# Order of GpSimd's work in an attention stage: scatters of the dispatch table ahead of, or behind, the normalising product

**Profile.** One profiled execution on the slowest core, in us unless ns is written; L12 is line 12 of the kernel. 1 busy time (PEld: TensorE's weight loads), 2 busy tenths in 40 slices (PEclk: granted clock), 3 DMA queues, 4 the chain that ended last, 5 costly groups with the idle time before them and its releaser, 6 DMA issues. The chain is left out here.

```text
span 5558.2 us, 101177 instructions
## 1 busy us (share of the span) xinstructions
PE 5396.9 (97%) x32816; PEld 4523.4 (81%) x32816; DVE 3933.2 (71%) x7327; ACT 2588.5 (47%) x3753; POOL 3006.6 (54%) x2620
## 2 busy tenths in 40 slices
PE   8999989999999999998999999999999999999999
PEld 7888866666666666666999999999999999999886
DVE  7777767777777777776666666666666666766656
ACT  2222223333334333333666666666666666666510
POOL 1222212565555555311777777777777777777514
PEclk9999999999999999999999999999999999999999
DMA  6555454444444444343667677777787667776648
GB/s 220 179 179 179 173 162 130 116 132 122 122 131 124 133 115 130 114 131 107 132 119 150 134 144 157 135 151 171 171 211 171 134 129 162 133 157 112 158 170 289
DMA packets 475980, 832.20 MB, mean 150 GB/s; under 512 B 56212, under 2 KB 157317, under 8 KB 473134
## 3 DMA queue, kind: packets, MB, share of 16 engines
q1 hardware_dynamic: 334894, 538.05, 30.4%
q0 software_dynamic: 140928, 292.13, 29.4%
HBM read 499.54 MB, written 330.47 MB: 149 GB/s over the span
## 5 line engine op out<-in xcount | busy, mean ns | idle before, releaser
L1701 POOL DMA_INDIRECT mid_base<-e_rows,e_ox x556 | 1168.0, 2101 | 370.9 <-POOL e_ox L1696 200.2
L1812 DVE TENSOR_TENSOR e_wgu_lo<-e_wgu,e_wgu_hi 128x2048 fp32r<-128x2048 f32 x278 | 637.4, 2293 | 804.9 <-ACT e_wgu_hi L1735 692.7
L1689 POOL DMA_INDIRECT e_xg<-mid_xn,e_ix x556 | 619.2, 1114 | 338.7 <-POOL e_ix L1686 228.7
L1748 ACT CAST e_xT_hi<-e_ps_t 128x512 fp32r<-128x512 f32 x556 | 299.2, 590 | 951.1 <-PE e_ps_t L1878 951.1
L1025 POOL DMA_INDIRECT mid_ids<-b_pairs,b_cell x512 | 612.9, 1197 | 148.9 <-issue 147.9
L1891 PE MATMUL e_ps_g<-e_xT_hi,e_wgu_hi 128*128 128x256 f32 x2224 | 652.3, 293 | 1.7 <-issue 1.7
L1891 PE MATMUL e_ps_g<-e_xT_lo,e_wgu_hi 128*128 128x256 f32 x2224 | 629.4, 283 | 0.0
L1891 PE MATMUL e_ps_u<-e_xT_hi,e_wgu_lo 128*128 128x256 f32 x2224 | 629.4, 283 | 0.0
L1891 PE MATMUL e_ps_u<-e_xT_hi,e_wgu_hi 128*128 128x256 f32 x2224 | 629.4, 283 | 0.0
L1891 PE MATMUL e_ps_u<-e_xT_lo,e_wgu_hi 128*128 128x256 f32 x2224 | 629.4, 283 | 0.0
L1891 PE MATMUL e_ps_g<-e_xT_hi,e_wgu_lo 128*128 128x256 f32 x2224 | 629.2, 283 | 0.0
(11 more groups left out here) (283 smaller groups left out, 13343.2 us busy)
## 6 DMA issues: line engine op xcount, KB each, us to landing
b_xT_hi<-mid_xT_hi SPq DMA_DIRECT2D x32, 1024.0 KB
b_xT_lo<-mid_xT_lo SPq DMA_DIRECT2D x32, 1024.0 KB
mid_base<-b_x SPq DMA_DIRECT2D x32, 1024.0 KB
e_wgu<-in_gate_w SPq DMA_DIRECT2D x62, 512.0 KB
e_wgu<-in_up_w SPq DMA_DIRECT2D x62, 512.0 KB
e_wd<-in_down_w SPq DMA_DIRECT2D x62, 512.0 KB
ec_cell<-mid_base SPq DMA_DIRECT2D x88, 256.0 KB, 5.1
b_q<-mid_q_hi SPq DMA_DIRECT2D x84, 256.0 KB
```

Of the source, the lines that this page charges most:

```text
L1689: pool.indirect_dma_start(xg[s][:, i, :], None, t["xn"], bass.IndirectOffsetOnAxis(ap=ix[s][:, i:i + 1], axis=0))\
L1701: pool.indirect_dma_start(t[f"base{i}"], bass.IndirectOffsetOnAxis(ap=ox[s][:, i:i + 1], axis=0), rows[s][:, i, :], None, compute_op=ALU.a ...
L1748: act.copy(xT_hi[s][:, i * DC // 2 * RB:(i + 1) * DC // 2 * RB], ps_t[i][:, :]).then_inc(xT_hi_ready, 1)
L1812: dve.tensor_tensor(wgu_lo[s][:, :], wgu[s][:, :], wgu_hi[s][:, :].bitcast(F32), ALU.subtract)\
```

**Timings so far.**

| | us |
|---|---|
| median of 3 runs | 5558.9 (5558.85 to 5559.59) |
| the profiled execution's own time | 5559.95 |
| its span in the profile | 5558.2 |
| PE busy (TensorE matmul) | 5396.9 (97%) |
| DVE busy (VectorE) | 3933.2 (71%) |
| ACT busy (ScalarE) | 2588.5 (47%) |
| POOL busy (GpSimd) | 3006.6 (54%) |

**Computes.**

```python
def reference(x, ...):
    xn = _layernorm(x, axis=-1)
    return x + _L0_attn_ref(xn, ...) + _L0_ffn_ref(xn, ...)

# attention, per head
dots = jnp.einsum('bhid,bhjd->bhij', q, k) * d ** (-0.5)
dots = jnp.where(mask[None, None], mask_value, dots)
attn = jax.nn.softmax(dots, axis=-1)
out = jnp.einsum('bhij,bhjd->bhid', attn, v)
...
out = out @ W_out + b_out
out = jnp.fft.fft(jnp.fft.fft(out.astype(jnp.float32), axis=-1), axis=-2).real

# feed-forward part
shared = jax.nn.silu(xf @ sh_gate_w) * (xf @ sh_up_w) @ sh_down_w
topk_idx, w = _route(xf, router_w, e_bias)
order = jnp.argsort(topk_idx.reshape(-1), stable=True)
sorted_x = xf[order // K]
...
return (shared + routed).reshape(Bq, Tq, Cq)
```

**Modification.** In each unit's loop on GpSimd, `finish(u - 1)` moves from ahead of the scatters to behind them. Nothing else changes: the same instructions, the same semaphores.

```diff
             for u in range(NU):
                 mask_diagonal(u)
-                if u:
-                    finish(u - 1)
                 g, part = (u - 1) // GU_UNITS - 1, (u - 1) % GU_UNITS
                 if 0 <= g < NG:
                     for i in range(part * 4 * TOPK // GU_UNITS, (part + 1) * 4 * TOPK // GU_UNITS):
                         scatter(g, i)
+                if u:
+                    finish(u - 1)
             finish(NU - 1)
```

**Outcome.** The kernel now needs 3.3% more time.

| | us |
|---|---|
| median before (8 runs) | 5558.9 (5550.1 to 5560.6) |
| median after (8 runs) | 5742.7 (5733.8 to 5751.9) |
| ratio after / before | 1.0333, 95% interval 1.0322 to 1.0345 |
| span of the profiled execution after | 5753.9 |

A forecast was written before the change was run, and what follows sets the result against it. The prediction took TensorE's single stream of attention and shared expert to set the pace. Waits for xT of 117 us less some 15 us of backlog gave about +100 us: 5660 us, range 5605 to 5700.

The forecast's parts named there:

- the chain: Odd units: late GpSimd product, then SyncE's store, then xT's load, for which TensorE waits at the next unit; 117 us.
- Size of the wait: TensorE's wait for xT after odd units: 4.3 us in the three-past-tile unit, 5.4 in the one-past-tile unit; 24 x 4.9 = 117.
- the 7.9 us read from the traffic: Time from SyncE's issue of the xT load to the transfer's end, used to place the landing at 1247.3 and 1301.5.
- the move of the scatters taken as free: On GpSimd, about eleven scatters change places with one product; only who waits for the product was said to count.
- masks freed from the queue behind the scatters: Masks on GpSimd no longer queue behind scatters; no gain claimed, as their reader comes several slots later.
- a backlog of VectorE and ScalarE worked off in the pauses: Vector and scalar engines may catch up while TensorE waits for xT; some 15 us taken back, an estimate.
- The way to the other side that was named: Scatters fill GpSimd's wait for reciprocals and worked-off backlog covers xT's late landing: 5559 us; chance of same 0.08.

**Why the prediction had the direction and the chain right and the size wrong.**

**Main cause, confirmed.** The prediction said: GpSimd's late product delays SyncE's store of it, the store delays the load of xT, the shared expert's input, behind it in the same queue, and TensorE waits for xT at the head of every even unit. That is the main cause of the 184 us. With only the load of xT moved ahead of that store, the changed kernel took 5590 us instead of 5743; the kernel before took 5559, and the same exchange changed nothing there (5556 against 5560 beside it). So about 153 of the 184 us hang on that one position in SyncE's queue. In the trace of the changed kernel, 23 waits for xT make 110.5 us in the waits view; by the start times of the matmuls they cost 117 us.

**Size of the wait: the sum came out by luck, its parts did not.** 24 units x 4.9 = 117 us were forecast. The stream runs in units with no to three past key tiles. The waits were 3.7 us ahead of units without past tiles (forecast 4.3) and 6.4 ahead of units with two (forecast 5.4). Errors offset each other. The transfer took longer than the 7.9 us read from the traffic: from the first issue to TensorE's first matmul it was 9.6 us in the unit looked at and 10.6 in the mean, and the second half landed 9.2 us after its issue in the median. On the other side the scatters ran faster, 1.05 us each instead of 1.20. And the units themselves changed. In units with three past tiles TensorE needed xT 2.5 us later than before, as these units became longer; in units with one the need came 2.8 us sooner, but so did the end of the masks, by 2.9 us.

**Missed: the price of a pause.** The prediction counted the time TensorE stands still and nothing behind it. After a pause of 5 us the granted clock was 0.52 and 0.62 in the next two stretches of 4 us, so for most of them at the lower level of 1.2 GHz, and the matmuls started 0.43 us apart instead of 0.23. That is 2.2 us a unit with two past tiles and 0.8 with none: 36 us. With TensorE kept busy in the wait by matmuls of constants the clock stayed at 1.00, and the first slot lost 0.6 us instead of 2.2. The Trainium skill, in "TensorE: Matmul & The Clock Gate", section "What's actually happening", says that the throttled clock is the default state and activity releases it; the trace agrees, with 0.52 behind the pause, and 1.00 in the same place when there was none.

**The step that failed: the move of the scatters taken as free.** The prediction said that what counts on GpSimd is who waits for the product, since the engine has idle time, and that masks freed from the queue behind the scatters gain nothing. But a run of ten or eleven scatters without a break hurts the other engines: towards its end TensorE's signals reach VectorE and ScalarE 1.5 to 5.4 us late by the trace, about 3 in the median, and TensorE then waits for VectorE. TensorE works through a unit in 12 slots. Before, the run began at the product and ended in the first slots of the next unit; the change moved its end into the late slots of the same unit. So 80 us in slots 1 to 6 of units with one and two past tiles were gained, and 119 us were lost in slots 7 to 11. The forecast had 15 us for a backlog of VectorE and ScalarE worked off in the pauses, a gain with another cause, and nothing for the loss; the net is a loss of 39 us by the traces, and of some 30 by the kernel at 5590 us.

That it is the run and not the late product was shown by two kernels with one more, useless product in the middle of the run. With it, and xT ahead of the store, the kernel with the late product took 5478 us; the kernel before, otherwise unchanged, took 5488. Both are over 1% below the kernel before, which took 5548 beside them, and their traces have no late signal.

**Forecast against sum.** 117 (waits) - 15 = about 100 us forecast. Found: 117 (waits for xT) + 36 (first slots at the low clock) + 119 (slots 7 to 11) - 80 (slots 1 to 6) = 192 us in the profiled pair, 184 in the timed medians. The time lay 43 us above the range of 5605 to 5700, which allowed for the size of the wait and not for a cost of its own behind each wait, nor for the scatters' effect on others.

**The way to the other side that was named**, a time near 5559 because scatters fill GpSimd's former wait for the reciprocals, did not come: GpSimd did use that wait (its idle time ahead of the product, for the reciprocals, fell from 466.5 to 115.2 us), but GpSimd was not what TensorE waited for.

**Open.** Why a long run of scatters delays TensorE's signals was not found, nor whether the break helps or the 1 us by which it holds the later scatters back. Nor is it known why filling TensorE's pauses also cut the loss in slots 7 to 11 (52 us instead of 119).

**What to carry to other kernels.**

When an operation moves to a later place, follow its result through the in-order queues: the transfer that suffers here needs nothing of the product and merely stands behind its store. Price a wait of TensorE with what the granted clock costs after it, and take as a warning any other engine whose wait the trace ends with "remote" while another issues a long run of small DMAs; an operation in the middle of the run is quickly tried. An engine with idle time is not free to reorder if its work disturbs others.

**What the runs showed of the hardware that was not expected.**

- Ten or eleven indirect DMAs of 128 small rows in one unbroken run on GpSimd, 1.05 to 1.2 us each: while the sixth to the tenth ran, semaphores that TensorE sends came 1.5 to 5.4 us late by the trace. VectorE's waits of that kind were 76.9 us before (54.0 + 22.9), 155.8 after, and none when one elementwise operation of 1.05 us stood behind the fifth scatter. Adding 50.7 us of GpSimd work made the kernel before 60 us faster, 1.1%.
- A product of GpSimd that ran into VectorE's two-input sum took 2.47 us instead of 1.29, and the small VectorE operation behind the sum took 1.23 us where the same one took 0.17 before. The Trainium skill, in the "GPSIMD Engine Reference", section "Key points", says that GpSimd shares its interfaces to SBUF with VectorE and that the two contend when VectorE reads two operands from SBUF; the trace agrees with 2.47 against 1.29. It explains little of the loss: 7 of 64 products were over 1.8 us after the change, 1 before. It may be why the scatters ran faster, which no run tested: a scatter takes 0.96 us in the median of either trace, and of those over 1.5 us (73 before, 28 after) 72 and 26 ran beside that two-input sum.
